# Doubled half-batch projections, three weight low parts made by TensorE and ScalarE, and a reordered prologue in a recurrent-attention and mixture-of-experts kernel

**Trace summary.** One profiled execution on the slowest core, in us unless ns is written; L12 is line 12 of the kernel. 1 busy time (PEld: TensorE's weight loads), 2 busy tenths in 40 slices (PEclk: granted clock), 3 DMA queues, 4 the chain that ended last, 5 costly groups with the idle time before them and its releaser, 6 DMA issues.

```text
span 424.1 us, 5642 instructions
## 1 busy us (share of the span) xinstructions
PE 394.9 (93%) x2032; PEld 195.9 (46%) x2032; DVE 312.1 (74%) x566; ACT 206.7 (49%) x403; POOL 37.1 (9%) x60
## 2 busy tenths in 40 slices
PE   2059998998999999999999999999999999999996
PEld 1038853443445444444454444444444444444442
DVE  4998989999857897679566898779647554544555
ACT  5974777575657345435558245443254332233232
POOL 3450003023200000101100000100100000000000
PEclk9999999999999999999999999999999999999999
DMA  7813531236000010000000010000000010000001
GB/s 249 274 67 118 191 111 74 76 108 227 2 2 0 2 49 0 2 0 2 0 1 2 0 51 0 2 0 1 2 0 2 0 49 2 1 2 0 0 2 49
DMA packets 11452, 18.23 MB, mean 43 GB/s; under 512 B 1184, under 2 KB 7328, under 8 KB 11424
## 3 DMA queue, kind: packets, MB, share of 16 engines
q1 hardware_dynamic: 11136, 17.83, 12.5%
q10 hardware_dynamic: 288, 0.04, 0.1%
HBM read 15.77 MB, written 2.10 MB: 42 GB/s over the span
## 4 chain that ended last, share of the span: by engine, by line
PE 80%; DVE 12%; issue 3%; ACT 3%; DMA 1%; POOL 1%; DVEq 0%; POOLq 0%
PE ps_gate L789 26%; PE ps_acc L814 26%; PE ps_up L789 26%; DVE hidden L597 2%; DVE G L537 2%; DVE h_lo L451 2%; DVE G L526 2%; DVE w_lo L589 1%; DMA x_nat<-in_x 1%; DVE G L531 1%; PE ps_h L752 1%; PE ps_h L760 1%; ACT L347 1%; PE ps_h L770 1%; DVE st L494 1%
## 5 line engine op out<-in xcount | busy, mean ns | idle before, releaser
L347 ACT ACTIVATE hidden<-ps_gate 128x512 f32<-128x512 f32 (+1 forms) x104 | 58.5, 563 | 185.2 <-PE ps_gate L789 184.8
L597 DVE TENSOR_TENSOR hidden<-hidden,ps_up 128x512 f32<-128x512 f32 (+1 forms) x104 | 66.8, 645 | 96.7 <-PE ps_up L789 84.6
L789 PE MATMUL ps_gate<-xn_hi,w_hi 128*128 128x512 f16 (+1 forms) x208 | 75.9, 365 | 2.2 <-DVE xn_lo L550 1.6
L789 PE MATMUL ps_up<-xn_hi,w_hi 128*128 128x512 f16 (+1 forms) x208 | 76.0, 365 | 0.0
L789 PE MATMUL ps_up<-xn_lo,w_hi 128*128 128x512 f16 (+1 forms) x208 | 76.0, 365 | 0.0
L789 PE MATMUL ps_up<-xn_hi,w_lo 128*128 128x512 f16 (+1 forms) x208 | 76.0, 365 | 0.0
L789 PE MATMUL ps_gate<-xn_hi,w_lo 128*128 128x512 f16 (+1 forms) x208 | 76.0, 365 | 0.0
L789 PE MATMUL ps_gate<-xn_lo,w_hi 128*128 128x512 f16 (+1 forms) x208 | 76.0, 365 | 0.0
L814 PE MATMUL ps_acc<-h_hi,w_hi 128*128 128x512 f16 x192 | 72.8, 379 | 1.3 <-DVE h_lo L451 1.2
L814 PE MATMUL ps_acc<-h_lo,w_hi 128*128 128x512 f16 x192 | 72.8, 379 | 0.0
L814 PE MATMUL ps_acc<-h_hi,w_lo 128*128 128x512 f16 x192 | 72.8, 379 | 0.0
(11 more groups left out here) (112 smaller groups left out, 353.1 us busy)
## 6 DMA issues: line engine op xcount, KB each, us to landing
w_stage<-in_weights SPq DMA_DIRECT2D x24, 384.0 KB, 3.3
x_nat<-in_x SPq DMA_DIRECT2D x8, 256.0 KB, 4.8
ctxT<-in_ctx SPq DMA_DIRECT2D x8, 256.0 KB, 4.9
xT<-in_xt SPq DMA_DIRECT2D x8, 256.0 KB, 5.4
out_y<-xT SPq DMA_DIRECT2D x8, 256.0 KB, 2.1
gate_w<-in_gate ACTq DMA_DIRECT2D x1, 32.0 KB, 2.8
par<-in_params ACTq DMA_DIRECT2D x1, 4.0 KB, 2.4
```

Of the source, the lines that this page charges most:

```text
L347: nc.scalar.activation(hidden[:, n % HRING, columns(half)], ps_gate[:, e % 2, 0:width(half)], ACT.Silu, scale=GU_UNSCALE).then_inc(silu_re ...
L597: nc.vector.tensor_tensor(h, h, ps_up[:, e % 3, 0:width(half)], ALU.mult).then_inc(prod_ready, 1)
L789: last = nc.tensor.matmul(acc, w[:, j, col], xx[:, kh, tok], start=(kh == 0 and i == 0), stop=(kh == KH - 1 and i == 2))
```

**Old kernel.**

| | before |
|---|---|
| time, median of 3 (range) | 425.33 us (425.23 to 425.43) |
| the profiled execution: its time, its span | 425.95 us, 424.1 us |
| TensorE (PE) busy | 394.9 us, 93% |
| VectorE (DVE) busy | 312.1 us, 74% |
| ScalarE (ACT) busy | 206.7 us, 49% |
| GpSimd (POOL) busy | 37.1 us, 9% |
| granted TensorE clock | 1.0 in every slice |

**Task.**

```python
# x, ctx: (16, 128, 256); B = 16 sequences, T = 128 steps, C = 256 channels
x = x + tanh(g_xattn) * wkv(time_decay, time_first, k=layernorm(x), v=ctx)   # a recurrence over T
x = x + tanh(g_ffn) * moe(layernorm(x))
...
# moe: 32 experts, hidden 256, inner 96, top 8 by softmax, shares under 0.05 dropped, rest renormalised
for e in experts:
    g, u = split(xn @ gate_up[e].T)
    acc += (silu(g) * u) @ down[e].T * combine[:, e]
```

**Modification.** The first eight units are taken two at a time: units 2d and 2d+1 of one pair share a bank, and one silu and one product serve both. The low parts of units 2, 3 and 4 are made on TensorE (64 times the float32 weights through a scaled identity, minus the high part through a negative one) and copied out by ScalarE. Those of 5, 6 and 7 go to GpSimd, that of unit 8 stays on VectorE. Dummy matmuls stand before and after the first keys. ScalarE multiplies the context by the tanh gate, so that the mix is one plain product over both channel halves. For the first pair VectorE adds the negative mean and multiplies by the scale straight from PSUM, where ScalarE did it with a mean term from GpSimd. The first unit's products with the high half of the input come before those with the low half. The statistics and norms of pairs 2 and 3, the third keys, the gate weights' split and the routing are moved later or earlier in the engines' programs, as shown; a few steps of pairs 2 and up inside the main loop move by a place or two.

```diff
-POOL_LOWS = (0, 1, 2, 3, 11, 12, 18, 19)
+POOL_LOWS = (0, 1, 5, 6, 7, 11, 12, 18, 19)
+PE_LOWS = (2, 3, 4)
...
+DOUBLES = OPEN // 2
...
+        def low_banks(j):
+            if PE_LOWS.index(j) % 2:
+                return ps_up[:, 2, :], ps_h[:, 0:C]
+            return ps_gate[:, 0, :], ps_gate[:, 1, 0:C]
...
+        def units_of(d):
+            return (d % DOUBLES * 2, d % DOUBLES * 2 + 1) if d < 2 * DOUBLES else (d,)
+        def tokens_of(d):
+            return slice(0, GTOK) if d >= 2 * DOUBLES else tokens(d // DOUBLES)
+        def product_of(n):
+            return DOUBLES + n // 2 if n < OPEN else n
+        def hidden_of(d):
+            u = units_of(d)
+            if len(u) == 1:
+                return hidden[:, u[0] % HRING, :]
+            return hidden[:, u[0]:u[0] + 2, tokens_of(d)]
+        def bank_of(ps_bank, d):
+            return ps_bank if d >= 2 * DOUBLES else ps_bank.rearrange("p (u t) -> p u t", u=2)
...
+        def act_weight_low(act, j):
+            act.wait_ge(diff_ready, PE_LOWS.index(j) + 1)
+            gu, down_part = low_banks(j)
+            nc.scalar.copy(w_lo[:, j, 0:GTOK], gu)
+            nc.scalar.copy(w_lo[:, j, GTOK:], down_part).then_inc(wl_act, 1)
+        def act_ctx(act, p):
+            act.wait_ge(ctx_loaded[p], 16)
+            v = ctxT[:, :, tokens(p)]
+            nc.scalar.activation(v, v, ACT.Copy, scale=tg[:, 0:1]).then_inc(ctx_ready, 1)
...
+            act.wait_ge(ident_ready, 1)
+            nc.scalar.activation(wide[:], ident[:], ACT.Copy, scale=WSCALE)
+            nc.scalar.activation(minus[:], ident[:], ACT.Copy, scale=-1.0).then_inc(wide_ready, 1)
...
             act_norm1(act, 0)
-            act_norm1(act, 1)
-            nc.scalar.activation(gate_hi[:], gate_w[:], ACT.Copy, scale=WSCALE).then_inc(gates_ready, 1)
             act.wait_ge(u_ready, 2)
             act_exp(act, 0)
+            act_ctx(act, 0)
+            act_norm1(act, 1)
             act_exp(act, 1)
             for j in range(4):
                 weight_high(act, j)
-            act_stats1(act, ch, 2)
-            act_stats1(act, ch, 3)
-            act_norm1(act, 2)
-            act_norm1(act, 3)
-            act_norm2(act, 0)
-            act_exp(act, 2)
...
+        def pool_first_scale2(pool):
+            pool.wait_ge(var2_ready, 1)
+            nc.gpsimd.tensor_tensor(rs2[:, 0], ve2[:, 0], halfpow[:].unsqueeze(2), ALU.pow).then_inc(rs2_ready, 1)
...
             pool_weight_low(pool, 1)
+            pool_first_scale2(pool)
+            pool.wait_ge(sums_ready, 3)
+            pool_weight_low(pool, 5)
+            pool_weight_low(pool, 6)
+            pool.wait_ge(x2_ready, 2)
+            pool_weight_low(pool, 7)
+            pool_scale2(pool, ch, 1)
             pool_scale1(pool, ch, 2)
...
+        def dve_first_norm2(dve):
+            dve.wait_ge(rs2_ready, 1)
+            nat = tail_at(0).rearrange("p (s c) -> p s c", c=C)
+            for i in range(PAIR):
+                last = nc.vector.tensor_scalar(xn2[:, 0, i, :], nat[:, i, :], less2[:, 0, i, :], rs2[:, 0, i, :],
+                                               ALU.add, ALU.mult)
+            last.then_inc(xn2_ready, 1)
+        def dve_values(dve, ch, p, halves=slice(0, KH)):
+            dve.wait_ge(ctx_ready, p + 1)
+            dve.wait_ge(F_ready, KH * p + halves.stop)
+            f = F[:, p % 2, halves]
+            ctx_now = ctxT[:, halves, tokens(p)].rearrange("p k (s t) -> p k s t", t=T)
+            ch.link(nc.vector.tensor_tensor(f[:, :, PAIR:, 1:], f[:, :, 0:PAIR, 1:], ctx_now, ALU.mult))
...
-        def dve_mix(dve, ch, kh):
-            num = G[:, kh, PAIR:, 0:T]
-            ch.link(nc.vector.scalar_tensor_tensor(num, num, tg[:, 0:1], G[:, kh, 0:PAIR, 0:T], ALU.mult, ALU.mult))
+        def dve_mix(dve, ch):
+            num = G[:, :, PAIR:, 0:T]
+            ch.link(nc.vector.tensor_tensor(num, num, G[:, :, 0:PAIR, 0:T], ALU.mult))
...
-            dve.wait_ge(gates_ready, 1)
-            nc.vector.scalar_tensor_tensor(gate_lo[:], gate_w[:], WSCALE, gate_hi[:], ALU.mult,
-                                           ALU.subtract).then_inc(gate_split, 1)
-            for kh in range(KH):
-                dve_values(dve, ch, 0, kh)
-                dve_scan(dve, ch, 0, kh)
+            dve_values(dve, ch, 0, slice(0, 1))
+            dve_scan(dve, ch, 0, 0)
+            dve_values(dve, ch, 0, slice(1, 2))
+            dve_scan(dve, ch, 0, 1)
             dve_sums(dve, ch, 0, 0)
             dve_sums(dve, ch, 0, 1)
             dve_inverse(dve, ch, 0)
             dve_inverse(dve, ch, 1)
-            dve_mix(dve, ch, 0)
-            dve_mix(dve, ch, 1)
+            dve_mix(dve, ch)
             dve_residual(dve, 0)
-            dve_values(dve, ch, 1, 0)
+            dve_values(dve, ch, 1)
+            dve_stats2(dve, ch, 0)
             dve_scan(dve, ch, 1, 0)
-            dve_stats2(dve, ch, 0)
-            dve_values(dve, ch, 1, 1)
+            dve_first_norm2(dve)
             dve_scan(dve, ch, 1, 1)
             dve_sums(dve, ch, 1, 0)
+            dve_x_low(dve, 0)
             dve_sums(dve, ch, 1, 1)
-            dve_inverse(dve, ch, 0, slice(0, 1))
-            dve_x_low(dve, 0)
-            dve_inverse(dve, ch, 0, slice(1, PAIR))
+            dve_inverse(dve, ch, 0)
             dve_inverse(dve, ch, 1)
-            dve_mix(dve, ch, 0)
-            dve_mix(dve, ch, 1)
+            dve_mix(dve, ch)
             dve_residual(dve, 1)
-            dve_prod(dve, 0, 0)
-            dve_weight_low(dve, 4)
+            dve_prod(dve, 0)
             dve_stats2(dve, ch, 1)
-            dve_prod(dve, 1, 0)
-            dve_prod(dve, 2, 0)
-            dve_prod(dve, 3, 0)
-            dve_weight_low(dve, 5)
-            dve_prod(dve, 4, 0)
-            dve_weight_low(dve, 6)
+            dve_prod(dve, 1)
+            dve_prod(dve, 2)
+            dve.wait_ge(gates_ready, 1)
+            nc.vector.scalar_tensor_tensor(gate_lo[:], gate_w[:], WSCALE, gate_hi[:], ALU.mult,
+                                           ALU.subtract).then_inc(gate_split, 1)
+            dve_weight_low(dve, 8)
+            dve_prod(dve, 3)
             dve_x_low(dve, 1)
-            dve_weight_low(dve, 7)
-            dve_prod(dve, 5, 0)
-            dve_prod(dve, 6, 0)
             dve_route_logits(dve, ch, 0)
-            dve_values(dve, ch, 2, 0)
-            dve_values(dve, ch, 2, 1)
-            dve_prod(dve, 7, 0)
-            dve_scan(dve, ch, 2, 0)
             dve_route_weights(dve, ch, 0)
+            dve_route_spread(dve, ch, 0)
...
+        def pe_warm(pe, count):
+            spare = ident[:].bitcast(F16)
+            for _ in range(count):
+                nc.tensor.matmul(ps_gate[:, 1, 0:PTOK], spare[:, 0:P], spare, start=True, stop=True)
...
+        def pe_weight_low(pe, j):
+            pe.wait_ge(wh_ready, j + 1)
+            if j == PE_LOWS[0]:
+                pe.wait_ge(wide_ready, 1)
+            if (i := PE_LOWS.index(j)) >= 2:
+                pe.wait_ge(wl_act, i - 1)
+            at = 0
+            for bank in low_banks(j):
+                cols = slice(at, at + bank.shape[1])
+                nc.tensor.matmul(bank, wide[:], w_stage[:, j % WRING, cols], start=True, stop=False)
+                last = nc.tensor.matmul(bank, minus[:], w_hi[:, j, cols], start=False, stop=True)
+                at = cols.stop
+            last.then_inc(diff_ready, 1)
...
+        def project_high(tok, gu, acc):
+            for kh in range(KH):
+                col = slice((kh * 2 + gu) * P, (kh * 2 + gu + 1) * P)
+                nc.tensor.matmul(acc, w_hi[:, 0, col], xn_hi[:, kh, tok], start=(kh == 0), stop=False)
+                nc.tensor.matmul(acc, w_lo[:, 0, col], xn_hi[:, kh, tok], start=False, stop=False)
+        def project_low(tok, gu, acc):
+            for kh in range(KH):
+                col = slice((kh * 2 + gu) * P, (kh * 2 + gu + 1) * P)
+                last = nc.tensor.matmul(acc, w_hi[:, 0, col], xn_lo[:, kh, tok], start=False, stop=(kh == KH - 1))
+            return last
...
+            else:
+                for i, n in enumerate(units_of(d)):
+                    last = project(n, tokens_of(d), 0, bank[:, i * PTOK:(i + 1) * PTOK])
...
+        def first_high(pe, d):
+            wait_low(pe, 0)
+            pe.wait_ge(xh_ready, d // DOUBLES + 1)
+            project_high(tokens_of(d), 0, gate_bank(pe, d)[:, 0:PTOK])
+            project_high(tokens_of(d), 1, up_bank(pe, d)[:, 0:PTOK])
+        def first_low(pe, d):
+            pe.wait_ge(xl_ready, d // DOUBLES + 1)
+            gates, ups = ps_gate[:, d % 2, :], ps_up[:, d % 3, :]
+            project_low(tokens_of(d), 0, gates[:, 0:PTOK])
+            project_low(tokens_of(d), 1, ups[:, 0:PTOK])
+            wait_low(pe, 1)
+            project(1, tokens_of(d), 0, gates[:, PTOK:]).then_inc(gate_done, 1)
+            project(1, tokens_of(d), 1, ups[:, PTOK:]).then_inc(up_done, 1)
...
             pe.wait_ge(ident_ready, 1)
+            pe_warm(pe, 28)
```

(226 more changed lines are left out.)

**Forecast.** TensorE was taken to bound the kernel once projections begin, a serial VectorE, ScalarE and GpSimd chain before that. 2.8 + 2.6 + 1.0 - 0.5 - 1.9 = 4.0 us off 425.3 gave 421.3 us, range 418.6 to 424.0.

**Outcome.** Change in run time: +0.39%.

| | before | after |
|---|---|---|
| time, median of 6 (range) | 425.43 us (425.23 to 426.19) | 427.15 us (426.44 to 428.21) |
| ratio after to before | | 1.0039, 95% interval 1.0026 to 1.0052 |
| the profiled execution: its time, its span | 425.95 us, 424.1 us | 426.82 us, 425.0 us |
| TensorE busy | 394.9 us | 406.3 us |
| VectorE busy | 312.1 us | 305.9 us |

The change made the kernel slower by 0.39%, some 1.7 us. In the median it lies 5.9 us above the forecast.

A forecast was written before the change was run, and what follows sets the result against it.

The forecast's parts named there:

- the projections would start 2.8 us earlier: Prologue: GpSimd's 0.64 us multiply goes and first high products skip the 0.70 us low part; start 2.8 us earlier.
- run at full pace at once for 2.6 us more: First 24 projection matmuls: dummy matmuls ahead let them run at the later pace, about 2.6 us.
- give back 2.4 us by the second half: Third keys' transposes among the projections cost 0.5 us; pair two's late norm and low part about 1.9 us.
- the first one: Once projections have begun, TensorE bounds the kernel: busy 9.74 of 10 us from 70 to 80.
- The recovered waits: VectorE's lighter load removes the 0.6 us silu wait and part of the idle at 60 and 100 us: about 1 us.
- The strongest way to a slower kernel: Prologue: slow float32 low products delay projections to near 31 us, VectorE absorbs the rest; about 427 us; slower given 0.10.

The follow-up runs named there:

- the final kernel of the experiments: Changed kernel with pair 3's statistics and norm earlier, pair 2's second scan one place later and pair 3's context scaling one place earlier: 423.7 us.

**Why the prediction was wrong.**

**The main cause.** The change moves pair 3's statistics and first norm from the prologue to just before their use (pairs and units are numbered from 0), and on VectorE it puts both scans of pair 2, which ran ahead of unit 0's scaled hidden values, between those and unit 2's. TensorE then stands idle for 3.39 us at the fourth keys (the transposes of pair 3's normalised input), and its granted clock falls to 0.50 behind that. With the norm early and the second scan (and one context scaling) moved out of the way, the same kernel takes 423.7 us instead of 427.15. The late norm alone, put into the kernel before, makes TensorE wait 3.58 us and costs it 4.1 us. With only the norm early, or only the scan and the context moved, the changed kernel takes 426.3 us: either hold alone keeps TensorE waiting.

**The prologue was right, its terms roughly so.** It was forecast that the projections would start 2.8 us earlier, run at full pace at once for 2.6 us more, and give back 2.4 us by the second half: 3.0 us ahead, and the 0.6 us wait at the silu gone. They started 2.3 us earlier (26.17 against 28.46); the first 24 projection matmuls took 2.99 us instead of 5.08, 2.1 us more; the silu's wait went; TensorE reached the first down products 3.2 us ahead (51.45 against 54.64), so 1.8 us were given back. The near hit is in part errors that cancel. Without the dummy matmuls the first projection starts at 28.96 us and the kernel takes 430.72.

**The failed step** was the first one: that TensorE bounds the kernel once its projections have begun, so that what it is ahead at 50 us stays. TensorE was nearly 100% busy in this stretch of the profile before, but only just. The chain of waits before ran through VectorE and ScalarE from 49.6 to 97.7 us (start us, us, what):

```profile
49.56 0.75 DVE hidden L597 x2
...
58.93 0.73 ACT w_stage L278
...
64.36 0.08 DVE h_lo L451
...
97.72 1.47 PE ps_acc L814 x6
```

In it the low part of unit 3 began at 64.36 us. In the changed kernel with pair 3's norm early it began at 64.03 us, 0.3 us earlier for a TensorE 3.1 us ahead, which waited 2.35 us for it. A high busy share said that TensorE had little idle time, not that the others had any to spare.

**The moved work had no term in the sum.** The forecast counted what left the prologue and never followed it to where it went. Statistics at 51.57 to 53.84, GpSimd's three small operations to 56.64 and a norm behind a wait for VectorE (57.74 to 58.72) could not meet TensorE's need at 55.4 us. Operations of the same kinds stand in the profile before, so their lengths could have been added up; that was not done.

**A fall of the clock was not in the sum either.** It was forecast that the clock would rise sooner, not that a new wait could lose it again. Filling that wait with dummy matmuls, with the wait for the data left as it is, took the time to 425.45 us: 1.7 us are the clock's.

**The recovered waits** were put at about 1 us, from the silu and the stretches at 60 and 100 us; the silu's 0.6 us and 2.2 us of idle time between 60 and 110 us went. That is more than forecast, but part of it is only that a TensorE that comes later waits less: in the fastest kernel of the experiments (423.7 us) 1.2 us of idle time stand in the same stretch.

**Warned of the wrong way.** The strongest way to a slower kernel was thought to be slow float32 products that hold up the prologue. They did not: TensorE made the three weight lows between 15.9 and 22.9 us and ScalarE had copied them out by 23.86, before the normalised input was there at 24.69. Behind the dummy matmuls the first two products took 1.13 us; without the dummies they took 2.08. That this warning named about 427 us, close to the 427.15 measured, is luck: its mechanism did not occur.

What stays open: the final kernel of the experiments is still 2.4 us above the forecast, with 3.0 us of waits for low parts left in its trace; whether VectorE's order could give those too was not tried, nor were its two moves tried apart. The other parts of the change (the merged products, the first pair's norm on VectorE) have no run of their own.

**What to carry to other kernels.**

When work leaves a crowded prologue, look up when its result is needed and add up its whole chain at the new place, engine by engine, the small operations too. Before an early start is counted as a gain, find the next meeting point of the engines and ask whether the slower one comes earlier as well. Where two chains guard one stretch, undoing either alone shows little (0.8 us each here, 3.4 us together), so try both together before either is acquitted.

**What was unexpected of the hardware.**

A wait can cost more than its length: 3.39 us idle in the changed kernel brought a further 1.7 us through the clock, 2.35 us idle with pair 3's norm early brought a fall too, 1.08 us with the scan moved as well brought none, and one execution of the kernel before with the late norm, idle for 3.58 us, showed none either. That execution took 428.04 us, the three others of the same program 429.39 to 430.45. The changed kernel scattered over 1.8 us, but there the mean clocks (0.987 to 0.992) do not put the six times in order, so its scatter is not explained.

The granted clock on record is not the whole story. In the kernel before it reads 1.0 from end to end, yet the first 24 projection matmuls stood 0.21 us apart and those from 34.06 us on 0.11. The distance between matmuls is the safer reading.

GpSimd's operations on 128x2 elements took 1.02 and 1.21 us for pair 3, where like ones at 36.45 and 35.40 us in the same run took 0.24 and 0.70; but another, at 36.78, took 1.28. VectorE was busy beside almost all of them. What differs is what it did (timelines of GpSimd and VectorE after):

```profile
35.40 0.70 POOL L480 TENSOR_TENSOR rs<-ve,halfpow 128x2 f32<-128x2 f32 x1 [0.42 <-DVE ve L565]
...
36.45 0.24 POOL L479 TENSOR_SCALAR ve<-dev 128x2 f32<-128x2 f32 x1
36.78 1.28 POOL L480 TENSOR_TENSOR rs<-ve,halfpow 128x2 f32<-128x2 f32 x1
...
53.97 1.02 POOL L479 TENSOR_SCALAR ve<-dev 128x2 f32<-128x2 f32 x1 [15.63 <-ACTq L328]
55.07 1.21 POOL L480 TENSOR_TENSOR rs<-ve,halfpow 128x2 f32<-128x2 f32 x1
```

```profile
35.23 1.28 DVE L659 TENSOR_TENSOR hidden<-hidden,ps_up 128x512 f32<-128x512 f32 x2
...
36.56 0.95 DVE L652 SCALAR_TENSOR_TENSOR w_lo<-w_stage,w_hi 128x768 f16<-128x768 f32 x1
```

The Trainium skill, "GPSIMD Engine Reference", notes in its table of specifications that GpSimd shares its SBUF interfaces with VectorE and contends with VectorE instructions that have two SBUF inputs. The trace fits: VectorE ran such instructions from 53.17 to 57.8 us and again at 36.56 us, while the one beside the 0.70 us operation has an input in PSUM (ps_up). But the third operation for pair 3, at 56.35 us, took only 0.29 us beside them, and no run here takes them away, so this stays an association.
